# Attention on one core: probabilities turned by VectorE and moved by DMA, with values, output and gate four units behind

## What was changed

VectorE turns the probabilities of a unit in 32 by 32 blocks inside their partitions, in one instruction. For each pair of units twelve DMAs from SyncE carry the blocks to the partitions of their keys. Scaling goes from VectorE to ScalarE, the copy of the value projection from ScalarE to VectorE. The values product, the output projection and the work on the gate run four units behind the scores, the value projection two units behind. Scores have two PSUM banks instead of one, the cosine product one buffer instead of two. The loops on all engines are flat over 256 units. The last two units are still transposed by TensorE.

```diff
+LAG = 4
+V_LAG = 2
+UNITS = NG * U
+BLK = 32
+BLKS = 10
+SCORE_COLS = BLKS * BLK
+LAST_PAIR = UNITS // 2 - 1
+
+
+def block_moves():
+
+    moves = []
+    for back in range(3):
+        for g in range(4):
+            source, target = (g - back, g) if g >= back else (g + 6 - back, g + 6)
+            if g < back:
+                target = g + 4
+            moves.append((g, (g - back) % 4, source, target, 2 if g >= back else 1))
+    return moves
+
+
+MOVES = block_moves()
...
-            m["qcos"] = [sb(d, f"qcos{i}", [P, GT]) for i in range(2)]
+            sb(d, "qcos", [P, GT])
+            ao0 = sb(d, "ao0", [P, 2, SEQ], F32R)
             m["qk"] = [[sb(d, f"qk{i}{k}", [P, GT]) for k in range(2)] for i in range(2)]
-            m["p"] = [sb(d, f"p{i}", [P, 384]) for i in range(2)]
-            m["pT"] = [sb(d, f"pT{i}", [P, 384]) for i in range(2)]
-            m["ao"] = [sb(d, f"ao{i}", [P, 2, SEQ], F32R) for i in range(2)]
+            m["p"] = [sb(d, f"p{i}", [P, SCORE_COLS]) for i in range(2)]
+            turned0 = sb(d, "turned0", [P, BLKS, 2, BLK])
             m["nmax"] = [sb(d, f"nmax{i}", [P, 2]) for i in range(2)]
             m["psum_"] = [sb(d, f"psum_{i}", [P, 2]) for i in range(2)]
             m["rsum"] = [sb(d, f"rsum{i}", [P, 2]) for i in range(2)]
             sb(d, "pos_cur", [P, 2, GJ], I32)
+            m["turned"] = [turned0, sb(d, "turned1", [P, BLKS, 2, BLK])]
+            m["ao"] = [ao0, sb(d, "ao1", [P, 2, SEQ], F32R)]
...
+            def move_blocks(n):
+
+                sp.wait_ge(s["d_turned"], 2 * n + 2)
+                if n >= 2:
+                    sp.wait_ge(s["d_pv"], 2 * n - 2)
+                for g, to, source, target, runs in MOVES:
+                    sp.dma_start(m["pT"][n % 2][to * BLK:(to + 1) * BLK, target:target + 6 * runs - 5:6, :, :].rearrange("p a k n -> p a (k n)"),
+                                 m["turned"][n % 2][g * BLK:(g + 1) * BLK, source:source + 6 * runs - 5:6, :, :].rearrange("p a k n -> p a (k n)")
+                                 ).then_inc(pT_in[n % 2], 16)
...
+            for n in range(LAST_PAIR):
+                it, u = divmod(2 * n + 1, U)
+                move_blocks(n)
...
+            def normalise(g, par):
+                act.wait_ge(s["d_rc"], g + 1)
+                for k, cols in enumerate((slice(0, 128), slice(128, 320))):
+                    last = nc.scalar.activation(m["p"][par][:, cols], m["p"][par][:, cols], ACT.Copy, scale=m["rsum"][par][:, k:k + 1])
+                last.then_inc(s["d_pn"], 1)
...
-            def group(it, more):
-                for u in range(U):
-                    g, h = it * U + u, u // 2
-                    act.wait_ge(s["d_t"], g + 1)
-                    nc.scalar.copy(m["pT"][u % 2][:, :], bank[3][:, 0:384]).then_inc(s["d_te"], 1)
-                    if more or u + 1 < U:
-                        exps(g + 1, (u + 1) % 2)
-                    act.wait_ge(s["d_pv"], g + 1)
-                    nc.scalar.copy(m["ao"][u % 2][:, 0, :], bank[4][:, 0:SEQ]).then_inc(s["d_ahi"], 1)
-                    if more or u + 4 < U:
-                        swap_halves(g + 4, u % 2)
-                    if u % 2 and (more or h + GJ < H):
-                        v_out(it * H + GJ + h, (u // 8 + 1) % 2, h % 4)
...
+            def attended(g):
+                act.wait_ge(s["d_pv"], g + 1)
+                nc.scalar.copy(m["ao"][g % 2][:, 0, :], bank[4][:, 0:SEQ]).then_inc(s["d_ahi"], 1)
+
+            for g in range(UNITS):
+                it, u = divmod(g, U)
+                normalise(g, g % 2)
+                if g + 1 < UNITS:
+                    exps(g + 1, (g + 1) % 2)
+                if g == LAG:
+                    wait_slot_rows(act)
+                if g >= LAG:
+                    attended(g - LAG)
+                if g + 4 < UNITS:
+                    swap_halves(g + 4, g % 2)
...
             def times_cos(r, par):
-                wait(dve, s["d_rope"], r - 1)
+                wait(dve, s["d_rope"], r)
                 dve.wait_ge(s["d_qs"], r + 1)
-                tt(m["qcos"][par][:, :].rearrange("p (b n) -> p b n", b=2), bank[par][:, :].rearrange("p (b n) -> p b n", b=2),
+                tt(m["qcos"][:, :].rearrange("p (b n) -> p b n", b=2), bank[par][:, :].rearrange("p (b n) -> p b n", b=2),
                    cos, ALU.mult).then_inc(s["d_cos"], 1)
 
             def masked_max(g, par):
 
-                dve.wait_ge(s["d_init"], 1)
-                wait_apart(dve, s["d_s"], g + 1, s["dve_carrier"])
-                for k, (cols, to) in enumerate(((slice(0, 128), slice(0, 128)), (slice(128, 320), slice(192, 384)))):
-                    last = nc.vector.tensor_tensor_reduce(out=m["p"][par][:, to], in0=bank[2][:, cols], in1=mask[:, cols], scale=-SCALE,
+                dve.wait_ge(s["d_s"], g + 1)
+                wait(dve, s["d_turned"], min(g - 1, 2 * LAST_PAIR))
+                for k, cols in enumerate((slice(0, 128), slice(128, 320))):
+                    last = nc.vector.tensor_tensor_reduce(out=m["p"][par][:, cols], in0=bank[2 + par][:, cols], in1=mask[:, cols], scale=-SCALE,
                                                           scalar=3e38, op0=ALU.add, op1=ALU.min, accum_out=m["nmax"][par][:, k:k + 1])
                 last.then_inc(s["d_max"], 1)
 
-            def normalise(g, par):
+            def reciprocals(g, par):
                 dve.wait_ge(s["d_exp"], g + 1)
                 nc.vector.reciprocal(m["rsum"][par][:, :], m["psum_"][par][:, :]).then_inc(s["d_rc"], 1)
-                dve.wait_ge(s["d_rc"], g + 1)
-                for k, cols in enumerate((slice(0, 128), slice(192, 384))):
-                    last = ts(m["p"][par][:, cols], m["p"][par][:, cols], m["rsum"][par][:, k:k + 1], None, ALU.mult)
-                last.then_inc(s["d_pn"], 1)
+
+            def turn_blocks(g):
+                n, b = g // 2, g % 2
+                dve.wait_ge(s["d_pn"], g + 1)
+                if n == 1 and b == 0:
+                    wait_slot_rows(dve)
+                if n >= 2 and b == 0:
+                    dve.wait_ge(pT_in[n % 2], 16 * len(MOVES) * (n // 2))
+                nc.vector.transpose(m["turned"][n % 2][:, :, b, :], m["p"][b][:, :]).then_inc(s["d_turned"], 1)
+
+            def v_out(i):
+                dve.wait_ge(s["d_v"], i + 1)
+                nc.vector.tensor_copy(m["v"][i // GJ % 2][:, i % GJ, :], bank[5][:, :]).then_inc(s["d_ve"], 1)
...
+            for g in range(UNITS):
+                it, u = divmod(g, U)
+                tile = GJ + (g - V_LAG) // 2 - 1
+                if g > V_LAG and g % 2 == 0 and tile < NG * H:
+                    v_out(tile)
+                if g + 1 < UNITS:
+                    masked_max(g + 1, (g + 1) % 2)
+                if g + 3 < UNITS:
+                    times_cos(g + 3, (g + 3) % 2)
+                if g < 2 * LAST_PAIR:
+                    turn_blocks(g)
+                if g + 1 < UNITS:
+                    reciprocals(g + 1, (g + 1) % 2)
+                if g >= LAG:
+                    attended_lo(g - LAG)
...
             def scores(g, par, b):
 
-                pe.wait_ge(s["d_rope"], 2 * (g // 2) + 2 if isinstance(g, int) else g + 2 - b)
-                wait(pe, s["d_max"], g)
+                pe.wait_ge(s["d_rope"], 2 * (g // 2) + 2)
+                wait(pe, s["d_max"], g - 1)
                 q, k = m["qk"][par]
                 at = b * SEQ
-                mm(bank[2][:, 0:128], q[:, at:at + 128], k[:, at:at + 128], start=True, stop=True)
-                mm(bank[2][:, 128:320], q[:, at + 128:at + 256], k[:, at + 64:at + 256], start=True, stop=True).then_inc(s["d_s"], 1)
+                mm(bank[2 + b][:, 0:128], q[:, at:at + 128], k[:, at:at + 128], start=True, stop=True)
+                mm(bank[2 + b][:, 128:320], q[:, at + 128:at + 256], k[:, at + 64:at + 256], start=True, stop=True).then_inc(s["d_s"], 1)
...
-            def units(it, first, end, more):
-                for u in range(first, end):
-                    g, (h, b) = it * U + u, divmod(u, 2)
-                    if more or u + 1 < U:
-                        scores(g + 1, ((u + 1) // 2) % 2, (u + 1) % 2)
-
-                    pe.wait_ge(s["d_pn"], g + 1)
-                    for k in range(3):
-                        last = nc.tensor.transpose(bank[3][:, k * P:(k + 1) * P], m["p"][u % 2][:, k * P:(k + 1) * P], m["ident"])
-                    last.then_inc(s["d_t"], 1)
-                    if it == 0 and u == 1:
-                        pe.wait_ge(s["w_lo"], QKV_PIECES + V_OUT_FIRST)
-                    if u > 0:
-                        project_out(it, u - 1)
-                    elif it > 0:
-                        project_out(it - 1, U - 1)
...
+            def attend(g):
+
+                n, b, u = g // 2, g % 2, g % U
+                pe.wait_ge(s["d_ve"], g // U * H + GJ * (u // 8 + 1))
+                if n < LAST_PAIR:
+                    pe.wait_ge(pT_in[n % 2], 16 * len(MOVES) * (n // 2 + 1))
```

(227 more changed lines are left out.)

109 lines of the change are left out of this document (27 added, 82 removed).

## The program it belongs to

```python
x = L0_attn_x                               # 16 sequences x 256 tokens x 256
xn = _layernorm(x)
# attention: 16 heads of 128, rotary positions, each token sees the last 64
q, k, v = split(einsum('bnd,ed->bne', xn, w_qkv)); q, k = _rope(q, k)
scores = einsum('bhnd,bhkd->bhnk', q, k) * 128 ** -0.5
att = softmax(where(valid, scores, -inf))   # valid = (j > i - 64) & (j <= i)
s = einsum('bhnk,bhkd->bhnd', att, v) @ w_o.T
# gate: 16 experts, top 2, and one shared expert
g = silu(ffn(xn))
out = x + s * g
```

## Baseline

| | |
|---|---|
| time, median of 3 runs | 1364.56 us (1360.48 to 1365.01) |
| profiled execution: time, span | 1361.61 us, 1359.8 us |
| mean granted TensorE clock | 0.998 |
| busy share of the span: PE, PEld | 97%, 85% |
| busy share: DVE, ACT, POOL | 68%, 72%, 63% |
| chain that ended last: PE | 93% |
| hardware DMA queue q1 | 43648 packets, 63.40 MB, 13.7% of 16 engines |

### One profiled run, no edit

How to read it: one execution, slowest core, us unless ns; L and a number is a source line. 1 busy time by engine, 2 the same in 40 slices (tenths; PEclk the granted TensorE clock), 3 DMA queues, 4 the chain that set the end, 5 groups by cost and what they waited for, 6 DMA issues and landing times.

```text
span 1359.8 us, 25379 instructions
## 1 busy us (share of the span) xinstructions
PE 1323.9 (97%) x7967; PEld 1161.6 (85%) x7967; DVE 928.8 (68%) x2847; ACT 978.2 (72%) x2601; POOL 851.7 (63%) x719
## 2 busy tenths in 40 slices
PE   5998999999999999999999999999999999999997
PEld 2677888888989898989898989898989898989996
DVE  7884444466777677767776777677767776777676
ACT  4656666787777777777777777777777777777775
POOL 0356666357666866686668666866686668667763
PEclk9999999999999999999999999999999999999999
DMA  8666555711001000100010001100100010001000
GB/s 313 258 230 208 167 163 158 175 48 36 13 1 63 25 8 1 63 28 6 2 61 28 5 3 61 29 4 8 56 27 6 11 53 28 5 16 44 20 1 32
DMA packets 50681, 83.81 MB, mean 62 GB/s; under 512 B 5120, under 2 KB 40064, under 8 KB 49792
## 3 DMA queue, kind: packets, MB, share of 16 engines
q1 hardware_dynamic: 43648, 63.40, 13.7%
q0 software_dynamic: 6912, 18.88, 5.7%
HBM read 55.00 MB, written 27.26 MB: 60 GB/s over the span
## 4 chain that ended last, share of the span: by engine, by line
PE 93%; ACT 2%; DVE 2%; DMA 2%; POOL 1%; issue 0%; SPq 0%; POOLq 0%; ACTq 0%; DVEq 0%
PE bank L1087 54%; PE bank L1347 6%; PE bank L1326 6%; PE bank L1273 6%; PE bank L1234 5%; PE bank L1348 4%; PE bank L1272 4%; PE bank L1245 3%; PE bank L1225 1%; PE bank L1105 1%; DMA xg<-in_x 1%; PE bank L1249 1%; DMA xs<-xn_rows,slot_cur 0%; PE bank L1098 0%; PE bank L1193 0%
## 5 line engine op out<-in xcount | busy, mean ns | idle before, releaser
L487 POOL TENSOR_TENSOR rot<-rot,keep 128x512 f32<-128x512 f32 x256 | 331.6, 1295 | 320.7 <-ACT rot L676 320.6
L492 POOL TENSOR_TENSOR qk<-qcos,rot 128x512 f32<-128x512 f32 x256 | 329.0, 1285 | 41.1 <-DVE qcos L985 4.3
L1087 PE MATMUL bank<-xb,wqkv_hi 128*128 128x512 f32 x1024 | 343.2, 416 | 0.0
L1002 DVE TENSOR_SCALAR p<-p,rsum 128x128 f32<-128x128 f32 (+1 forms) x512 | 275.8, 578 | 9.0
L993 DVE CUSTOM_DVE_ANT_0 p<-bank,keep 128x128 f32<-128x128 f32 (+1 forms) x512 | 146.1, 322 | 161.3 <-PE bank L1273 160.3
L1087 PE MATMUL bank<-wo_hi,ao 128*128 128x256 f32 x1024 | 245.0, 302 | 0.9 <-DVE ao L1043 0.9
L675 ACT COPY rot<-bank 64x512 f32<-64x512 f32 x256 | 149.1, 582 | 98.5 <-PE bank L1087 98.0
L685 ACT ACTIVATE p<-p,nmax 128x128 f32<-128x128 f32 (+1 forms) x512 | 216.2, 427 | 0.8 <-DVE nmax L993 0.6
L1087 PE MATMUL bank<-xb,wqkv_lo 128*128 128x512 f32 x512 | 201.3, 393 | 0.0
L716 ACT CAST ao<-bank 128x256 fp32r<-128x256 f32 x256 | 95.3, 372 | 126.3 <-PE bank L1348 121.8
L985 DVE TENSOR_TENSOR qcos<-bank,keep 128x512 f32<-128x512 f32 x256 | 175.6, 686 | 6.6 <-ACT rot L676 6.2
(11 more groups left out here) (164 smaller groups left out, 2535.7 us busy)
## 6 DMA issues: line engine op xcount, KB each, us to landing
slot_rows<-yc SPq DMA_DIRECT2D x80, 128.0 KB, 2.0
we<-in_we SPq DMA_DIRECT2D x6, 1024.0 KB, 6.7
qkv_raw<-in_wqkv SPq DMA_DIRECT2D x9, 512.0 KB, 5.9
xg<-in_x SPq DMA_DIRECT2D x8, 512.0 KB, 9.2
xn_rows<-xn SPq DMA_DIRECT2D x8, 512.0 KB, 5.0
xT_groups<-xT_raw SPq DMA_DIRECT2D x8, 512.0 KB, 3.9
shared_rows<-ysh SPq DMA_DIRECT2D x8, 512.0 KB, 4.8
xb_raw<-xT_groups SPq DMA_DIRECT2D x8, 512.0 KB
```

Source lines behind the costliest of these rows:

```text
L487: nc.gpsimd.tensor_tensor(rot, rot, sin, ALU.mult).then_inc(s["d_sin"], 1)
L492: nc.gpsimd.tensor_tensor(m["qk"][head_par][par][:, :], m["qcos"][par][:, :], m["rot"][par][:, :], ALU.add).then_inc(s["d_rope"], 1)
L1002: last = ts(m["p"][par][:, cols], m["p"][par][:, cols], m["rsum"][par][:, k:k + 1], None, ALU.mult)
L1087: last = mm(dst, w[a], v[b], start=start and i == 0, stop=stop and i == 2, skip_group_check=shared_bank)
```

## Measured

Run time went up by 1.8%.

The kernel with the change took 1386.44 us (median; 1384.72 to 1387.12, 4 runs) against 1362.56 us before (1360.48 to 1365.01, 4 runs): ratio 1.018, 95% interval 1.0166 to 1.0194. It became slower by 24 us where 70 us less were forecast. The profiled execution has a span of 1384.0 us against 1359.8 us, at a mean granted clock of 0.973 against 0.998.

A forecast was written before the change was run, and what follows sets the result against it. What TensorE issues was taken to bound the kernel: 1,364.6 us less 61 for transposes, less 20 for the values matmul's wait for a copy, plus 8 at the end, about 1,292 us; range 1,274 to 1,328.

The forecast's parts named there:

- What bounds the kernel before: Attention units: what TensorE issues sets the time, busy 100.00 of 100 us; 256 units of 4.21 us make about 1,078 us.
- What the change takes off TensorE: Per attention unit: three transposes, 0.24 us (61 us), and a wait for a copy, about 0.1 us (20 us).
- the transposes: TensorE, 254 of 256 units: three transposes a unit go, saving 0.24 us a unit, 61 us.
- the wait of the values product for their copy: TensorE before the values matmul: 0.34 us where elsewhere it takes 0.23, so about 0.1 us a unit, 20 us saved.
- ScalarE and VectorE stay under the unit: Work moved between ScalarE and VectorE: both stay under a unit of 3.9 us, though ScalarE gets close.
- The end pays some 8 us for the lag: End of the kernel: the last four units have nothing to hide moves and copies behind, some 8 us added.
- The queue: SyncE's DMA issues: twelve a pair of units, priced by a 0.33 us store, about 4 to 6 us in 7.8 us.
- The rival named in the prediction: SyncE's queue: moves at 1 us each need 12 us a pair, TensorE waits, end near 1,800 us; chance slower 0.10.
- The lag itself: Moved blocks: 7 to 8 us of latency set against nearly three units (11 us) of lag.

## Afterwards

### Why the prediction was wrong

**The main cause.** SyncE's queue became the limit of the attention stage. A pair of units needs twelve DMA issues, and these hold the queue for 7.97 us on average, 0.64 us from start to start and some stretched to 1 to 2 us; with four other transfers that is 16 x 7.97 + 2.7 = 130.2 us for a group of 32 units. TensorE needs 124.9 us for the group once it waits for nothing. With six of the twelve moves left out and all else as in the change the kernel took 1295.5 us instead of 1386.4 us. With those six put back as transfers of only 2 KB it took 1382.9 us: what counts is the number of issues, hardly the bytes. So the change gains 67 us as long as the queue is not full, and the full queue costs 91. These kernels leave part of the attention out; their times tell what the moves cost, not what a whole kernel with fewer moves would take. Whether a second engine could issue a part of the moves was not tried.

**What bounds the kernel before: right. What the change takes off TensorE: the sum was right by luck.** The prediction had 0.24 us a unit for the transposes and 0.1 us for the wait of the values product for their copy. With six moves a group fell from 135.6 to 124.9 us, 0.33 us a unit, so the sum of 0.34 held. Its terms did not. The wait for the copy was hardly there: the page of the kernel before has 1.7 us of it in the whole run.

```profile
L1347 PE MATMUL bank<-pT,v 128*128 128x192 f32 x512 | 127.5, 331 | 1.7 <-ACT pT L712 1.7
```

The distance of 0.34 us that the prediction read was one of 12 above 0.3 us in 128 units; the mean (four groups, 3 to 6) was 0.237 us before and 0.233 us with six moves. The transposes cost more than read. From the start of the first to the next matmul they took 0.247 us, and the first started 0.163 us after the last scores matmul, where with them gone the output projection starts after 0.028 us. That makes 0.38 us; 0.05 us of it came back as longer distances within the output projection.

**ScalarE and VectorE stay under the unit: right.** With six moves both were idle part of the time (busy 324 and 280 of 400 us) while TensorE was busy for 399. The block transpose took 0.50 us and the whole value copy 0.69 us on VectorE; the scaling took 0.40 and 0.44 us on ScalarE, as its exponentials did.

**The end pays some 8 us for the lag: right in kind, short in size.** From the last masked maximum to the end it was 10.5 us before and 19.6 us with six moves, 9 us more. In the kernel as changed it is 26.8 us, 16 us more than before. There the moves come late, and the granted clock is lower: it was 0.77 on average in the last 27 us. No run took this end apart.

**The queue: this is the step that failed.** The prediction took the price of an issue from a store that took 0.33 us, and made of the twelve moves of a pair of units "about 4 to 6 us of issuing in 7.8 us", so that TensorE would never wait for them. The moves took 0.597 us each, at 0.64 us from start to start, 7.97 us a pair. That is a factor of 1.8 on the price of one issue, and it lies on the wrong side of a threshold: at 6.65 us a pair (ten moves, 1313.4 us) the kernel would have come out inside the range of 1,274 to 1,328 us, at 7.97 us it is slower than before. The rival named in the prediction was this one, with a price of 1 us an issue and an end near 1,800 us. Its mechanism was right, its chance of 0.10 too small, and there was no case in it between 0.33 and 1 us. The trace of before had a warning: transfers issued right behind another took 0.51 and 0.98 us there (the gate's rows behind a store, x's next group behind the gate's rows), and those with nothing just ahead took 0.33 to 0.38. Twelve issues at 0.51 and 0.98 us would make 6.1 and 11.8 us by estimate, on both sides of the 7.8 us of a pair. The lag itself was long enough: with ten of the twelve moves TensorE waited for moved blocks only 2.2 us in the whole run.

**What stood behind the moves: not in the sum at all.** SyncE's queue also carries the rows of x, the output and the gate's rows. The rows of x were put behind twelve moves, and VectorE waited 5.7 us for them in each of seven groups, with TensorE soon behind it and its clock at half for 6.8 us after. Loading them ahead of the moves brought the kernel from 1386.4 to 1359.2 us, and no further, as the queue itself still needs 131 us a group. With six moves the same edit brought nothing (1295.4 for 1295.5 us). In the last group GpSimd waited 11.8 us for the store of the group before, and the step it falls in lasted 13.4 us where 3.9 us is usual. In this group alone GpSimd's fetch into the store's buffer stands four units earlier in its order. VectorE had finished the output at 1254.8 us, but the twelve moves of a pair stood ahead of the store, and SyncE issued it at 1266.95; in the kernel before the store went out 0.02 us after the output, and the wait was 0.4 us. This was read from the traces and not taken away in a run; with six moves the wait is 6.5 us.

**The account.** A group (mean of groups 2 to 7) of the kernel as changed takes 135.9 us: 130.2 us of queue; 4.4 us (3.5 to 4.8) in which the queue has nothing to issue, since VectorE waits for x's rows; the 1.3 us left are short gaps between pairs. Of VectorE's own wait of 5.7 us the queue still works through the first part. With six of the moves cut to 2 KB it is 16 x 7.91 + 2.7 = 129.3, 4.6 us of rest and the same 1.3, together 135.2, as measured. With the rows loaded first it is 130.8, 0.3 us of rest and 1.3, together 132.4, as measured.

The Trainium skill (DMA: Bandwidth & Descriptors, Issuing engines are not separate DMA queues) says that the time the sequencer needs to initiate a DMA is usually small relative to the DMA. Here it was not small: 0.597 us of issue set the time, with the DMA engines busy for a fifth of it. By the section Rules for kernel authors of the same page many small transfers should be joined into a large one. No run joined any; that ten moves of 8 and 16 KB in place of twelve took 73 us less agrees with it, as does the small part that the bytes had.

### What to carry to other kernels

A queue that issues DMAs is an engine with a busy time of its own: count its issues per turn of the loop, price them by issues of their own kind that stand back to back (where the trace has none, carry the back-to-back prices of others as a range), and compare the sum with the turn of the limiting engine, with room for the stretched ones. Near that threshold a few issues decide between gain and loss: two of twelve made the difference between 1313.4 and 1386.4 us around a kernel before of 1362. So what saves issues (fewer, larger moves) is worth more than what saves bytes. When a queue gets a new, dense load, look up everything else that stands in it, and put what is needed soon ahead. Read a term of a sum from the mean of many units, not from one: two terms here were each wrong by about 0.1 us a unit, and only their sum was right.

### What the runs showed of the hardware

A move inside SBUF cost nearly the same to issue on SyncE whatever it carried: 0.589 us for 2 KB in 16 pieces, 0.591 us for 8 KB in 32, 0.597 us for 16 KB in 64. A queue at rest before a move made no difference of note: with six moves the queue rested for some 4 us in each pair, and the first move still took 0.585 us. Ordinary loads of 512 KB did depend on what stood just ahead. The load of x's rows took 0.37 us before, 0.59 us right behind moves, 0.43 us right behind another load, and 0.38 us again where, with six moves and these rows first, the queue had rested 1.5 us behind a move. Why moves inside SBUF cost 0.6 us and a lone store 0.33 us is open; no run separated it. Some issues were stretched: 45 of 1524 took over 0.8 us, up to 1.95 us, 31 us more than the median in all, and nothing in the trace says what held them. The 256-byte pieces themselves took 17 to 18 ns each on a DMA engine (mean), in all seven kernels with moves.
